# Four graph layers on one core: when the two sets of weights are loaded, split and put in place

## The diff under test

The weights become 14 pieces in the order of their first use, and eight stage slots hold them. The first set is split at steps -3 to 1, and TensorE waits for each block of weights at its first use. The second set is loaded from step 8 on, one piece every second step; GpSimd splits it, and both parts are stored in a DRAM tensor `ahead`. Around graph 64 each block comes from there straight into the weight tiles, after the last use of the old one. The selectors are sums over the identity on VectorE. The gate's bias is split on GpSimd, at steps -2 and -1. Steps themselves keep their order.

```diff
+STAGES = 8
+AHEAD_STEP = 8
+SPREAD = 2
...
+        ahead = nc.dram_tensor("ahead", (3, 2, 128, KC, 2 * D), F32, kind="Internal").ap()
...
-        stage = sb("stage", [128, 2, KC, D // 2])
+        stage = sb("stage", [128, STAGES, KC, D // 2])
+        ahead_hi = sb("ahead_hi", [128, 2, KC, D // 2], F32R)
...
-        CHANGES = {-2: range(0, 4), 0: range(4, 6), 2: range(6, 12)}
...
+        PIECES = [("c00", 0, QK_ORDER[0] * 128, 128), ("c02", 0, QK_ORDER[2] * 128, 128),
+                  ("c01", 0, QK_ORDER[1] * 128, 128), ("c10", 0, QK_ORDER[3] * 128, 128),
+                  ("c12", 0, QK_ORDER[5] * 128, 128), ("c11", 0, QK_ORDER[4] * 128, 128),
+                  ("V", 1, 0, COLS), ("V", 1, COLS, COLS),
+                  ("O", 1, D, COLS), ("O", 1, D + COLS, COLS),
+                  ("h", 2, 0, COLS), ("h", 2, COLS, COLS),
+                  ("gate", 2, D, COLS), ("gate", 2, D + COLS, COLS)]
+        READY = {name: n + 1 for n, (name, _, _, _) in enumerate(PIECES)}
+        SPLIT_STEPS = {-3: range(0, 3), -2: range(3, 6), -1: range(6, 8), 0: range(8, 11), 1: range(11, 14)}
...
+            def load_piece(m):
+                name, region, at, n = PIECES[m % len(PIECES)]
+                if m >= len(PIECES) + STAGES:
+                    j = m - len(PIECES) - STAGES
+                    sp.wait_ge(s[f"ahead_out{j % 2}"], 32 * (j // 2 + 1))
+                elif m >= STAGES:
+                    sp.wait_ge(s["w_split"], m - STAGES + 1)
+                sp.dma_start(stage[:, m % STAGES, :, 0:n], REGIONS[region][0][m // len(PIECES)][:, at:at + n].rearrange("(c p) n -> p c n", p=128)
+                             ).then_inc(w_in[m % STAGES], 16)
+            def keep_piece(j):
+                name, region, at, n = PIECES[j]
+                sp.wait_ge(s["ahead_lo"], j + 1)
+                sp.dma_start(ahead[region, 0][:, :, at:at + n], ahead_hi[:, j % 2, :, 0:n].bitcast(F32)).then_inc(s[f"ahead_out{j % 2}"], 16)
+                sp.dma_start(ahead[region, 1][:, :, at:at + n], stage[:, (len(PIECES) + j) % STAGES, :, 0:n]).then_inc(s[f"ahead_out{j % 2}"], 16)
+            def load_next(name):
+                region, at = whole(name)
+                for i in range(2):
+                    sp.wait_ge(s[f"ahead_out{i}"], 16 * len(PIECES))
+                for i in range(2):
+                    sp.dma_start(REGIONS[region][1 + i][:, :, at].bitcast(F32), ahead[region, i][:, :, at]).then_inc(w_next[name], 16)
...
             load_x(x, 0, 0)
-            sp.dma_start(idf[:], ident).then_inc(s["const_in"], 16)
-            sp.wait_ge(s["setup_pool"], 1)
-            for i, src in enumerate((sel_src, sel_dst)):
-                rows = src.rearrange("(p k q a) n -> q (p k) a n", p=PARTS, k=2, q=QUADS)
-                for q in range(QUADS):
-                    for pk in range(2 * PARTS):
-                        at = q * GROUP + 4 * pk
-                        sp.dma_start(sel_stage[at:at + 4, i, :], rows[q, pk][:, 4 * q:4 * q + 4]).then_inc(s["const_in"], 16)
+            sp.dma_start(idf[:], ident).then_inc(s["ident_in"], 16)
             load_x(x, 1, 1)
-            for n in range(2):
-                load_piece(n)
-            for i in range(2, 4):
-                load_x(x, i, i)
+            for m in range(6):
+                load_piece(m)
             for pair in range(PAIRS):
-                sp.dma_start(cols[:, pair, :], b_cols[pair]).then_inc(s["v_in"], 16)
-                sp.dma_start(vec[:, pair, :, :], vecs[pair].partition_broadcast(128)).then_inc(s["v_in"], 16)
-                sp.dma_start(hb_row[:, pair, :], h_b[pair].partition_broadcast(PARTS)).then_inc(s["v_in"], 16)
-                sp.dma_start(wf_stage[pair], w_vf[pair][:, D:2 * D].rearrange("(c p) n -> p c n", p=128)).then_inc(s["wf_in"], 16)
+                sp.dma_start(cols[:, pair, :], b_cols[pair]).then_inc(s["cols_in"], 16)
             load_adj(0, 0)
-            for n in range(2, 6):
-                load_piece(n)
+            load_x(x, 2, 2)
+            for m in range(6, 8):
+                load_piece(m)
+            load_x(x, 3, 3)
+            sp.dma_start(vec[:, 0, :, :], vecs[0].partition_broadcast(128)).then_inc(s["vec_in0"], 16)
+            for pair in range(PAIRS):
+                sp.dma_start(hb_row[:, pair, :], h_b[pair].partition_broadcast(PARTS)).then_inc(s["hb_in"], 16)
+            sp.dma_start(wf_stage[0], w_vf[0][:, D:2 * D].rearrange("(c p) n -> p c n", p=128)).then_inc(s["wf_in0"], 16)
+            for m in range(8, len(PIECES)):
+                load_piece(m)
             for i in range(4, SLOTS):
                 load_x(x, i, i)
             load_adj(HALF_SLOTS, 1)
-            for n in range(6, len(PIECES)):
-                load_piece(n)
+            sp.dma_start(wf_stage[1], w_vf[1][:, D:2 * D].rearrange("(c p) n -> p c n", p=128)).then_inc(s["wf_in1"], 16)
+            sp.dma_start(vec[:, 1, :, :], vecs[1].partition_broadcast(128)).then_inc(s["vec_in1"], 16)
             def straight(k):
+                j, odd = divmod(k - AHEAD_STEP, SPREAD)
+                if odd == 0 and 0 <= j < len(PIECES):
+                    load_piece(len(PIECES) + j)
+                if odd == 0 and 2 <= j < len(PIECES) + 2:
+                    keep_piece(j - 2)
...
+                for p in range(2):
+                    if k == B - 3 + p:
+                        for i in [0, 2, 1]:
+                            sp.wait_ge(s[f"qk_ps{i}"], B - 1 + p)
+                            load_next(f"c{p}{i}")
...
+                if k == B - 1:
+                    sp.wait_ge(s["m_v"], B)
+                    load_next("V")
+                if k == B + 1:
+                    sp.wait_ge(s["o_ps"], B)
+                    load_next("O")
...
-            ahead = {-8: range(0, 2), -2: range(2, 6), 0: range(6, 8), 2: range(8, 12)}
-            for k in range(ALL + STEPS_BEHIND):
-                for n in ahead.get(k - B, ()):
-                    load_piece(len(PIECES) + n)
+                if k == B + 1:
+                    sp.wait_ge(s["g_gate_ps"], B)
+                    load_next("gate")
+            for k in range(0, ALL + 5):
...
+            def head_bias(pair):
+                row = hb_row[:, pair, :]
+                at = 9 * pair
+                pool.tensor_copy(hb_part[:, 0, :], row).then_inc(s["hb_step"], 1)
+                pool.wait_ge(s["hb_step"], at + 1)
+                pool.tensor_tensor(hb_rest, row, hb_part[:, 0, :], ALU.subtract).then_inc(s["hb_step"], 1)
+                pool.wait_ge(s["hb_step"], at + 2)
+                pool.tensor_copy(hb_part[:, 1, :], hb_rest).then_inc(s["hb_step"], 1)
+                pool.wait_ge(s["hb_step"], at + 3)
+                pool.tensor_tensor(hb_rest, hb_rest, hb_part[:, 1, :], ALU.subtract).then_inc(s["hb_step"], 1)
+                pool.wait_ge(s["hb_step"], at + 4)
+                pool.tensor_copy(hb_part[:, 2, :], hb_rest)
+                pool.tensor_scalar(hb_acc, hb_part[:, 0, :], idf[0:PARTS, 0:1], None, ALU.mult).then_inc(s["hb_step"], 1)
+                for p in range(1, PARTS):
+                    pool.wait_ge(s["hb_step"], at + 3 + 2 * p)
+                    pool.tensor_scalar(hb_rest, hb_part[:, p, :], idf[0:PARTS, p:p + 1], None, ALU.mult).then_inc(s["hb_step"], 1)
+                    pool.wait_ge(s["hb_step"], at + 4 + 2 * p)
+                    dst = hb3[0:PARTS, pair, :] if p == PARTS - 1 else hb_acc
+                    pool.tensor_tensor(dst, hb_rest, hb_acc, ALU.add).then_inc(s["hb_step"], 1)
+                pool.wait_ge(s["hb_step"], at + 9)
...
+            def setup(k):
+                if k in (-2, -1):
+                    pool.wait_ge(s["hb_in"], 16 * PAIRS)
+                    pool.wait_ge(s["ident_in"], 16)
...
+                j, odd = divmod(k - AHEAD_STEP, SPREAD)
+                if odd == 1 and 1 <= j < len(PIECES) + 1:
+                    j -= 1
+                    m = len(PIECES) + j
+                    n = PIECES[j][3]
+                    src = stage[:, m % STAGES, :, 0:n]
+                    pool.wait_ge(w_in[m % STAGES], 16 * (m // STAGES + 1))
+                    if j >= 2:
+                        pool.wait_ge(s[f"ahead_out{j % 2}"], 32 * (j // 2))
+                    pool.tensor_copy(ahead_hi[:, j % 2, :, 0:n], src).then_inc(s["ahead_hi"], 1)
+                    pool.wait_ge(s["ahead_hi"], j + 1)
+                    pool.tensor_tensor(src.bitcast(F32R), src, ahead_hi[:, j % 2, :, 0:n].bitcast(F32), ALU.subtract).then_inc(s["ahead_lo"], 1)
...
-            def change(pair, k):
-                if pair:
-                    for use in {-2: ("qk_ps1",), 0: ("m_v",), 2: ("o_ps", "g_h_ps", "g_gate_ps",)}[k]:
-                        act.wait_ge(s[use], B)
-                        act.nop(nofuse=True)
-                for n in CHANGES[k]:
-                    m = pair * len(PIECES) + n
-                    act.wait_ge(w_in[m % 2], 16 * (m // 2 + 1))
```

(185 more changed lines are left out.)

## The program it belongs to

```python
def pair(x, adj, m, g):                       # run with layers (0, 1), then (2, 3)
    h = relu(layernorm(x))
    q, k, v = heads(h @ Wq + bq), heads(h @ Wk + bk), heads(h @ Wv + bv)      # 6 heads of 64
    probs = softmax(q @ k.T / 8 + where(adj, 0, -9e15))
    x = x + merge(probs @ v) @ Wf + bf
    h = relu(layernorm(x))
    p = einsum('bnd,ade->bane', h, W)                                         # 12 heads of 32
    z = leaky_relu(tanh(p) @ w_src + (tanh(p) @ w_dst).T, 0.2)
    att = softmax(where(adj, z, -999))
    f = elu(merge(att @ p) + b)
    gate = sigmoid(h @ H_w.T + H_b)
    return x + gate * f + (1 - gate) * h
```

## Where the time went without the edit

| | before |
|---|---|
| three runs, us | 2197.77 to 2201.46, median 2199.91 |
| profiled execution, us | 2200.55 (span 2198.6) |
| TensorE busy, whole span | 2068.9 us (94%) |
| ScalarE / VectorE / GpSimd busy | 2061.2 (94%) / 1626.4 (74%) / 1501.2 (68%) us |
| TensorE busy, 0 to 51.9 us | 7.05 us |
| TensorE busy, 51.9 to 98.6 us | 25.69 us, granted clock 0.77 |
| TensorE busy, 120 to 1040 us | 919.93 us, granted clock 1.00 |
| selector transfers issued (36) | 2.13 to 13.60 us |

### Its profile

The page is one execution under the profiler, slowest core; times in us unless marked ns, Lnnn a source line. Parts: engine busy times, 40 slices in busy tenths (PEclk is TensorE's granted clock), DMA queues, the critical chain, the costliest instruction groups (busy, mean ns, idle before and its releaser), DMA issues.

```text
span 2198.6 us, 57665 instructions
## 1 busy us (share of the span) xinstructions
PE 2068.9 (94%) x19852; PEld 1909.4 (87%) x19852; DVE 1626.4 (74%) x3887; ACT 2061.2 (94%) x7066; POOL 1501.2 (68%) x2698
## 2 busy tenths in 40 slices
PE   1699999999999999999769999999999999999994
PEld 1599999999999999999669999999999999999983
DVE  2377878777787878787657787878787877878774
ACT  1499999999999999999869999999999999999996
POOL 0167777777777777777546777777777777777764
PEclk9799999999999999999979999999999999999998
DMA  3100000010100000010110100000010100000000
GB/s 107 48 21 28 27 26 30 24 32 24 32 23 28 28 28 28 25 42 23 45 49 23 32 24 28 28 28 28 24 31 25 32 24 29 27 28 24 13 16 18
DMA packets 65464, 66.04 MB, mean 30 GB/s; under 512 B 22038, under 2 KB 64924, under 8 KB 65180
## 3 DMA queue, kind: packets, MB, share of 16 engines
q1 hardware_dynamic: 65180, 62.37, 9.3%
HBM read 37.18 MB, written 25.17 MB: 28 GB/s over the span
## 4 chain that ended last, share of the span: by engine, by line
PE 76%; ACT 15%; DVE 4%; POOL 2%; issue 1%; DMA 1%; SPq 1%; POOLq 0%; DVEq 0%; ACTq 0%
PE psum L642 31%; PE psum L652 15%; PE psum L634 6%; ACT LG L401 4%; PE psum L719 4%; PE psum L747 4%; PE psum L758 4%; PE psum L683 3%; ACT LA L395 2%; PE psum L694 2%; PE psum L689 2%; PE psum L703 2%; PE psum L733 1%; ACT LG L454 1%; ACT QKT L409 1%
## 5 line engine op out<-in xcount | busy, mean ns | idle before, releaser
L401 ACT ACTIVATE LG<-LG,neg_max 128x128 f32<-128x128 f32 x1536 | 601.5, 406 | 8.9 <-DVE neg_max L573 8.5
L548 DVE CUSTOM_DVE_ANT_0 LA<-psum,neg_bias 128x128 f32<-128x128 f32 x768 | 172.4, 287 | 341.6 <-PE psum L719 341.6
L376 POOL TENSOR_TENSOR prod<-th,vec 128x384 f32<-128x384 f32 x256 | 255.2, 1019 | 184.8 <-ACT th L460 184.8
L401 ACT ACTIVATION_READ_ACCUMULATOR LG<-LG,neg_max 128x1 f32 x1536 | 314.7, 205 | 0.0
L395 ACT ACTIVATE LA<-LA,neg_max 128x128 f32<-128x128 f32 x768 | 302.6, 437 | 2.4 <-DVE neg_max L548 2.4
L569 DVE COPY_PREDICATED_SCALAR LG<-no_edge,no_edge_score 128x1536 f32 x128 | 244.2, 1908 | 2.3 <-ACT LG L454 2.3
L573 DVE TENSOR_REDUCE neg_max<-LG 128x12 f32<-128x1536 f32 x128 | 224.4, 1753 | 13.6 <-DVE LG L569 0.5
L314 POOL TENSOR_SCALAR var_eps<-mv 128x1 f32<-128x1 f32 x256 | 56.8, 222 | 257.2 <-DVE mv L530 176.4
L652 PE MATMUL psum<-hT_hi,qk_hi 128*128 128x256 f32 x1152 | 208.2, 289 | 3.2 <-DVE hT_lo L516 3.2
L642 PE MATMUL psum<-hg_hi,gT_hi 128*128 128x384 f32 x768 | 203.6, 373 | 0.5 <-DVE gT_lo L553 0.5
L652 PE MATMUL psum<-hT_lo,qk_hi 128*128 128x256 f32 x1152 | 197.7, 281 | 0.0
(11 more groups left out here) (125 smaller groups left out, 6400.5 us busy)
## 6 DMA issues: line engine op xcount, KB each, us to landing
xin<-x SPq DMA_DIRECT2D x64, 192.0 KB, 2.3
x_mid<-x SPq DMA_DIRECT2D x64, 192.0 KB, 1.9
xin<-x_mid SPq DMA_DIRECT2D x64, 192.0 KB, 2.3
out<-x SPq DMA_DIRECT2D x64, 192.0 KB, 1.9
stage<-w_qk SPq DMA_DIRECT2D x8, 288.0 KB, 3.0
stage<-w_vf SPq DMA_DIRECT2D x8, 288.0 KB, 3.0
stage<-w_hg SPq DMA_DIRECT2D x8, 288.0 KB, 2.9
adj<-adj SPq DMA_DIRECT2D x32, 64.0 KB, 2.4
```

Of the source, the lines that this page charges most:

```text
L376: last = pool.tensor_tensor(prod[:, i, :], th[:], vec[:, r.pair(k - 2), 2 + i, :], ALU.mult)
L401: last = act.activation(head, head, ACT.Exp, bias=neg_max[:, 1, a:a + 1], accum_out=den[:, a:a + 1])
L548: last = dve.tensor_tensor_reduce(LA[:, i * N:(i + 1) * N], bank(6 + i // KC)[:, (i % KC) * N:(i % KC + 1) * N], neg_bias[:, (k) % 2, :], ...
```

## A guess before measuring

The prediction took the pipeline drain at the weight change and the start to cost time, with GpSimd bounding next. Sum: 2199.9 - 38 (seam) - 38 (start) + 7 (GpSimd splits) = 2131 us, range 2110 to 2153.

## Timing with the edit

Faster: a run takes 3.0% less time than it did.

The kernel after the change takes 2132.46 us (median of four runs, 2132.28 to 2133.24) against 2198.84 for the kernel before, run beside it: a ratio of 0.9699, 95% interval 0.9682 to 0.9716.

A forecast was written before the change was run, and what follows sets the result against it.

The forecast's parts named there:

- The three terms: Forecast parts of the sum: 38 us back at the seam, 38 us back at the start, 7 us charged for GpSimd's splits.
- The seam: Change of weights around graph 64: splits in the step's order drain the pipeline, costing 40 us; 38 us counted back.
- The start: Kernel start: selector transfers gone, weights stream in early; full step near 77 instead of 115.05 us, 38 us back.
- What bounds the new start: Kernel start: GpSimd's head biases, ten operations near 1 us or less for each pair, ahead of graph 3's normalization.
- GpSimd's price in the steady steps: Fourteen steps with a GpSimd split, some 2.5 us ahead of the normalization: 0.5 us a step charged, 7 us.
- The strongest way to the other side: GpSimd's split and blocked queue cost 6 us in fourteen steps, start gives 10, seam stays: about 2274 us; slower 0.02.

## Looking back

### Why the prediction was right

It forecast 2131 us, and 2132.46 were measured. The main cause is idle time of TensorE that is gone at two places. By the spans of the profiled executions (67.9 us shorter), the start gave 36.0 us and the change of weights 38.5 us; GpSimd's splitting ahead took 8.0 back; all the rest together is about 1.5 us. The medians of the runs differ by less, 66.4 us. The three terms were each within 2 us of what was measured. That the sum came within 1.5 us is in part luck: a start 2 us too good and a price 1 us too low stand against 0.5 us more at the seam and the 1.5 us of the rest, which the forecast did not have.

- The seam: forecast, that splits standing in the order of the steps drain the pipeline, and that 38 us come back. Thirteen steps there went from 245.6 to 207.1 us, and TensorE's 30.8 us of waits for the low parts of the new weights (`qk_lo`, `vf_lo` and `hg_lo`) went to none. With the second set split in place again, but through eight stage slots and with the new start, the kernel took 2148.24 us and the seam cost 21.8 us. So both named parts are real: the split in place (21.8) and the transfers through two slots (16.8, of which about 2.4 by an estimate from the trace is that TensorE no longer waits for all pieces at once). The forecast's 40 us came from steps of 15.81 us, averaged over eight distances of which the first, at the start, was only 15.2; ahead of the seam they took 15.92, which makes it 38.6.
- The start: forecast, 38 us, with the full step near 77; measured 36.0, and 79.06. The selector transfers were worth 11.1 us of it (put back, the kernel took 2143.59 us). The other 25 us no run takes apart: the weights arrive and are split earlier, each is awaited at its own use, and the biases left VectorE. The trace names one piece, a wait of 12.98 us for the last weight pieces that is gone. The forecast had the gate-bias load land near 14 us, and it came at 16.2: the 4.5 KB took 5.9 us, while the DMA engines were 0.99 busy. It put graph 0 near 37 and graph 2 near 61; their value products stood at 42.77 and 65.09. So the total of the start is in part luck: graph 0 came 6 us later than forecast, and the way from there to the full step took 36.3 us instead of 40.
- What bounds the new start: forecast, GpSimd with ten operations near 1 us for each of two biases. They took 16.3 to 26.3 and 27.6 to 38.4 us. The point stands: with the bias splits left out the kernel took 2124.84 us, 7.6 less. But the other engines' work follows so closely that 21 us of GpSimd's work are worth only 8: moving the biases to VectorE gave 2.4 us (2130.11), since that engine then waited for their load ahead of a weight split.
- GpSimd's price in the steady steps: forecast, 0.5 us for each of fourteen pieces, 7 us; thirty steps took 485.6 instead of 477.6 us, 0.57 a piece (about 0.26 for each of the six of 384 columns and 0.83 for each of the eight of 576). With the transfers kept and the 28 operations left out they took 477.6 us (the kernel 2125.24). A piece of 576 columns is 0.66 us for the copy and 1.43 for the difference, one of 384 is 0.50 and 1.01: about 26 us in all, of which less than a third reached the end. The forecast saw it enter by the wait for the normalization; the chain shows the residual sum, the ELU and, behind them, VectorE's mask and maximum as well. Beside the larger pieces a product of VectorE also took 1.36 instead of 0.96 us; it was not on the chain there, and what it adds no run shows.
- The strongest way to the other side, 6 us in each step with a split and the seam staying, did not come about: the queue that held the transfers never held TensorE up in the seam.

The Trainium skill, GPSIMD Engine Reference, section 4.1 (Engine selection), puts GpSimd at about half of VectorE's speed for operations with two inputs and near its rate for one. This case agrees for the first: the same difference over 576 columns took 1.43 us on GpSimd and 0.75 us on VectorE. For one input the rows go both ways: a scaling of 128x384 in fp32 took 0.51 us on GpSimd beside 0.55 us for VectorE's copy of 128x384, but the biases' scaling of 3x384 in bf16 took 1.25 us on GpSimd and 0.40 us on VectorE.

That a load awaited by an engine holds everything behind it was seen when the split of the gate biases was moved to VectorE: it stood until 16.62 us, and weight splits that had begun at 15.34 began at 20.54. The Trainium skill, PSUM — Partial Sum Buffer, section Engine vs sequencer instructions, calls the queues of ScalarE, VectorE and GpSimd strict FIFO, and the trace agrees.

### What to carry to other kernels

When the data of a second phase is known from the start, prepare it in the first phase on the engine with idle time, and put it in place between the last old use and the first new one: here a stop of 38.6 us turned into 8.0 us, spread over thirty steps. More stage slots, with each weight awaited at its own use and the split still in place, brought the stop down to 21.8 us. At a kernel's start, count what stands in the transfer queue ahead of the first chain: 36 tiny transfers cost their whole issue time, 11 us. Before moving work off a chain, see what it will wait for on the other engine, and how far behind the next chain is: 21 us of GpSimd work were worth 8 us, and 2.4 by a move that brought its wait along. When a step's length is read from a trace, leave out the first ones: one short distance in eight made the seam look 1.4 us dearer.

### What the runs showed of the hardware

- A load of 4.5 KB took 5.9 us from its issue at 10.34 us to its landing, with the DMA engines 0.99 busy in that time (before the change 6.9 us, also at 0.99); the first load of 192 KB, with nothing issued ahead of it, took 2.5 us.
- The same scaling of 3x384 on GpSimd took 1.26 us for the first bias (at 21.63) and 2.33 us for the second (at 32.55). GpSimd's spans are rough in a profile, and the cause was not tried; with the selector transfers put back the two took 1.26 and 2.34 us again.
- VectorE's product of two tiles in SBUF, 128x768 in fp32, took 0.96 us in the steps without a split and 1.36 us where the last 0.5 us of GpSimd's difference over 576 columns ran beside it (in seven of the eight such steps; 1.28 us in one). Beside a difference over 384 columns, which had all but ended, it took 1.03 to 1.04 us.
- GpSimd with 14 pieces split every second step moved the chain off TensorE although GpSimd was busy only 376.8 of 485.6 us (78%): its share alone did not show that it would hold others up. Other places in the step were not tried.
